# Attention block on one core: query halves taken in the other order, the opening reordered by halves, sixteen matmuls added whose results nobody reads

## What was changed

Order of the halves, of the prologue, and added matmuls.

The first half of the queries (4 steps) comes before the second (8 steps) in every unit. The prologue makes the first half's operands first, computes only the first half's row maxima of unit 0, and starts unit 0; the second half's maxima run in steps 0 to 2 of unit 0, and later units' maxima run from step 4 of the unit before to step 1 of their own. The part of the modulation that only the end needs moves into steps 3 to 5 of unit 0 and partly to GpSimd. Both key loads of a unit now wait for the last score of the unit two before. The late work on the third block of tokens moves from the tail into the last unit. Sixteen float32 matmuls `ones x tables` are put into the prologue.

```diff
-HALVES = [1, 0]
+HALVES = [0, 1]
...
-ORDER = [0, 1, 3, 2]
+ORDER = [0, 1, 2, 3]
...
-        (NU - 1, 6): [("f2", 0)], (NU - 1, 8): [("f2", 1)], (NU - 1, 11): [("weights", 0)]}
-TAIL = [("yT", 2), ("norm", 1), ("x1", 2), ("rank", 0), ("yT", 3), ("z", 2), ("x1", 3), ("z", 3),
-        ("zT", 2), ("router", 2), ("zT", 3), ("fin", 0), ("fin", 1), ("router", 3), ("f1", 2), ("compare", 1),
-        ("gelu", 2), ("f1", 3), ("f2", 2), ("gelu", 3), ("weights", 1), ("f2", 3), ("rank", 1), ("fin", 2),
-        ("fin", 3)]
+        (NU - 1, 6): [("f2", 0)], (NU - 1, 7): [("f2", 1)], (NU - 1, 8): [("yT", 2)], (NU - 1, 9): [("x1", 2)],
+        (NU - 1, 10): [("z", 2), ("weights", 0)], (NU - 1, 11): [("zT", 2), ("router", 2)]}
+TAIL = [("norm", 1), ("rank", 0), ("yT", 3), ("x1", 3), ("f1", 2), ("z", 3), ("fin", 0), ("fin", 1), ("zT", 3),
+        ("router", 3), ("gelu", 2), ("f2", 2), ("compare", 1), ("f1", 3), ("gelu", 3), ("weights", 1), ("f2", 3),
+        ("rank", 1), ("fin", 2), ("fin", 3)]
...
+EARLY_PROJ = [0, 1, 4, 5, 2, 3, 6, 7]
...
+MAX_AT = {0: (0, 2), 1: (3, 13), **{v: (NC * (v - 1) + 4, NC * v + 1) for v in range(2, NU)}}
...
+PRE = [("proj", n, 1) for n in EARLY_PROJ[:4]] + [("max", m, 0) for m in range(NM_END[0])] + \
+    [("turn", 0, 0), ("wqk", 0, 1), ("proj", 2, 1), ("proj", 3, 1)]
...
+            def load_first_s8(half):
+
+                n = slice(512 * half, 512 * half + 512)
+                sp.wait_ge(qkH_done, 2 * half + 2)
+                sp.wait_ge(qkL_done, 2 * half + 2)
+                for s, part in enumerate((0, 1, 0)):
+                    sp.dma_start(s8[s * 32:(s + 1) * 32, :, n].bitcast(F32),
+                                 q8[0:32, part::2, n].bitcast(F32)).then_inc(first_s8[half], 16)
...
             def load_keys(u, half):
                 sp.wait_ge(k_staged[half], 32 * (u + 1))
                 if u >= 2:
-                    sp.wait_ge(score_mm, 2 * (NC * (u - 2) + LAST[HALVES.index(half)] + 1))
+                    sp.wait_ge(score_mm, 2 * NC * (u - 1))
...
+            for half in HALVES:
+                load_first_s8(half)
+                store_q8(half)
+            for half in HALVES:
+                stage(0, 0, half)
+                stage(0, 1, half)
+                load_first_queries(half)
+                load_keys(0, half)
...
+            def warm(n, bank):
+
+                tile = bank_free("warm", 0, 0, bank=bank)
+                for _ in range(n):
+                    mm(tile, ones[:], tables[:, 0:512], start=True, stop=True, skip_group_check=True)
...
+            transposes(0)
+            modulation()
+            transposes(1)
+            pe.wait_ge(qkv_in, 16)
+            project_block(0)
+            project_block(1)
             pe.wait_ge(wsplit_done, 4)
...
+            warm(3, 0)
+            for n in EARLY_PROJ[:6]:
+                project(0, n)
+            warm(2, 4)
+            map_q(0, 0)
+            for n in EARLY_PROJ[6:]:
+                project(0, n)
+            warm(2, 2)
+            transposes(2)
+            transposes(3)
+            warm(1, 6)
+            map_q(0, 1)
+            project_block(2)
+            project_block(3)
+            value_map()
+            pe.wait_ge(memsets, 9)
+            for kind, n, u in PRE:
+                if kind == "max":
+                    if n == 0:
+                        warm(4, BANK[kind, n, u])
+                    max_scores(u, n)
+                elif kind == "turn":
+                    warm(1, BANK[kind, n, u])
+                    turn(u, n)
...
+            for bank in (0, 1, 2, 3):
+                content_read(bank)
+            warm(3, 0)
```

More of the change, by code:

```diff
@@ new lines, with by_step @@
+SHIFT = {2: 1}
+PREP = [(2, 0, "proj", 0), (2, 1, "proj", 1), (3, 0, "proj", 2), (3, 1, "proj", 3), (5, 0, "wqk", 0), (5, 1, "proj", 4),
+        (6, 0, "proj", 5), (6, 1, "wqk", 1), (7, 0, "proj", 6), (7, 1, "proj", 7)]
+PREP_1 = [(0, 0, "proj", 6), (0, 1, "proj", 7), (2, 0, "wqk", 1)]
+JOBS = {}
+for _u in range(1, NU):
+    for _c, _p, _kind, _n in PREP_1 if _u == 1 else PREP:
+        JOBS[(0 if _u == 1 else NC * (_u - 2) + SHIFT.get(_u, 0)) + _c, _p] = (_kind, _n, _u)
+def by_step(first, later):
+    at = {}
+    for u in range(1, NU):
+        for c, what in first if u == 1 else later:
+            at.setdefault((0 if u == 1 else NC * (u - 2) + SHIFT.get(u, 0)) + c, []).append((u, what))
+    return at
@@ new lines, with plan, act_cost @@
+COPY_STEP = [(LAST[ph] + LAG + 1) % NC for ph in range(2)]
+MODULATION = {3: [("rows", 0, 0), ("rows", 1, 0)], 4: [("rows", 2, 0)], 5: [("wo", 0, 0)]}
+def plan():
+    def act_cost(g):
+        t, c = divmod(g, NC)
+        return (G * CHUNKS[c][4] + STEP_COST + COPY_COST * (c in COPY_STEP) + HIGH_COST * len(KH_AT.get(g, ())) +
+                JOB_COST * sum((g, p) in JOBS for p in range(2)) + LATE_COST * len(LATE.get((t, c), ())))
+    maxes, turns = {}, {}
+    for v, (first, last) in MAX_AT.items():
+        items = list(range(NM_END[0] if v == 0 else 0, NM))
+        cost = [max_width(i, part) * n + MAX_COST for _, i, part, _, n in MAXES]
+        act = [act_cost(g) for g in range(first, last + 1)]
+        at, total = 0, sum(cost[m] for m in items)
+        for g in range(first, last + 1):
+            while items and (g == last or at + cost[items[0]] / 2 < total * sum(act[:g - first + 1]) / sum(act)):
+                m = items.pop(0)
+                at += cost[m]
+                maxes.setdefault(g, []).append(("max", m, v))
+                if m + 1 in NM_END:
+                    turns.setdefault(g + 1, []).append(("turn", NM_END.index(m + 1), v))
+    steps = []
+    for g in range(NC * NU):
+        t, c = divmod(g, NC)
+        mine, order = list(maxes.get(g, ())), []
+        norm = [("norm", 1, t - 1)] if c == 3 and t else [("norm", 0, t)] if c == 7 else []
+        for left, rest in ((4, [("scores", 0, t)]), (3, [JOBS.get((g, 0))] + [("scores", 1, t)]),
+                           (2, turns.get(g, []) + MODULATION.get(g, []) + [("values", 0, t)]), (1, [JOBS.get((g, 1))] + norm)):
@@ L237, in adaln_block, with evicted, roped, rope_tile @@
         O = ps[:, 6, :]
[L239 to L250, removed]
-        def proj_count(u, n):
[L254 to L264, removed]
+        def proj_count(u, n):
+            return 8 * u + (EARLY_PROJ.index(n) if u < 2 else n) + 1
+        def evicted(u, n):
+            if u == 0 and PROJ[n][1] == 0:
+                return first_ev, EARLY_PROJ.index(n) + 1
+            return proj_ev, proj_count(u, n) - 4
+        def roped(u, a, half):
+            if u == 0 and half == 0:
+                return first_rope, a + 1
+            return rope_done, 4 * u + (2 * half + a if u < 2 else 2 * a + half) - 1
+        def rope_tile(u, a, half, rot):
+            if u == 0 and half == 1:
+                return ynat[:].rearrange("p t c -> p (t c)")[:, T * rot + 512 * (1 - a):T * rot + 512 * (1 - a) + 512]
+            n = 512 * (1 - a if u < 2 else half)
+            return rope[:, rot, n:n + 512]
         x_in = [sem(f"x_in{i}") for i in range(QD)]
@@ L387, in _, with load_first_queries @@
-            for u in range(1, NU):
-                for half in HALVES:
-                    stage(u, 0, half)
+            def load_first_queries(half):
+                sp.wait_ge(q_staged[half], 32)
+                sp.dma_start(stack[0][0:SR, 0, half].bitcast(F32).rearrange("p j n -> p (j n)"),
+                             staged[0, 0, half]).then_inc(queries_in[half], 16)
+            for half in HALVES:
[6 more added lines that the diff above has]
+                load_keys(0, half)
@@ L390, in _ @@
+            for i in range(2, QD):
+                store_q8(i)
+            sp.wait_ge(q8_out[1], 32)
+            for u in range(1, NU):
+                stage(u, 0, 0)
+                if u == 1:
+                    stage(u, 1, 0)
+                    load_keys(u, 0)
+                stage(u, 0, 1)
                 if u + 1 < NU:
-                    sp.wait_ge(proj_mm, 8 * (u + 1))
-                    if u == NG - 1:
-                        sp.wait_ge(q8_out[1], 16)
                     load_s8(u + 1)
-                for half in HALVES:
-                    stage(u, 1, half)
@@ L397, in _ @@
[L397 to L400, removed]
+                if u > 1:
+                    stage(u, 1, 0)
+                    load_keys(u, 0)
+                stage(u, 1, 1)
+                load_keys(u, 1)
             od = out.rearrange("b (t p) c -> p (b t) c", p=128)
@@ L467, in projected, with q_high @@
                                      bias=bias).then_inc(proj_ev, 1)
[L469 to L470 removed]
+            def q_high(u, ph):
+                half = HALVES[ph]
                 act.wait_ge(wqk_mm, 2 * u + ph + 1)
@@ L506, in turned @@
                     act.wait_ge(row_in[half], 16 * v)
-                nc.scalar.copy(nmT[half], ps[0:8 * G, work(v - 1, "turn", ph), 0:128]).then_inc(nmT_done, 1)
```

(191 more changed lines are left out.)

450 lines of the change are left out of this document (179 added, 271 removed).

## The computation

```python
mod = (silu(c) @ wmod)                       # sa, ca, ga, sb, cb, gb
h = layernorm(x) * (1 + ca) + sa
q, k, v = split(h @ c_attn_w.T + c_attn_b)   # heads of 8
q_lat, k_lat, v_lat = q @ q2l_w.T, k @ kv2l_w.T, v @ kv2l_w.T   # 32 wide, + biases
q_lat, k_lat = rope(q_lat), rope(k_lat)
att = softmax(causal(((q_lat @ wqk_w.T + wqk_b) @ k_lat.T) * 32 ** -0.5))
x = x + ga * (heads(att @ v_lat @ l2o_w.T + l2o_b) @ cproj_w.T + cproj_b)
h = layernorm(x) * (1 + cb) + sb
# per sequence: the half of the tokens with the largest router score
w = sigmoid(h @ w_router) * is_in_top_half(h @ w_router)
x = x + gb * (h + w * (gelu(h @ W1 + b1) @ W2 + b2))
```

## Baseline

| what | value |
| --- | --- |
| median of 3 runs | 482.28 us |
| profiled execution: its own time / its span | 481.89 us / 480.0 us |
| TensorE matmul busy | 400.8 us (84%), 2354 instructions |
| VectorE busy | 310.7 us (65%) |
| ScalarE busy | 267.0 us (56%) |
| GpSimd busy | 196.3 us (41%) |
| mean granted TensorE clock | 0.911 |
| chain that ended last | PE 54%, DMA 15%, DVE 13%, ACT 6% |

### One profiled run, no edit

The page is one execution under the profiler, slowest core; times in us unless marked ns, Lnnn a source line. Parts: engine busy times, 40 slices in busy tenths (PEclk is TensorE's granted clock), DMA queues, the critical chain, the costliest instruction groups (busy, mean ns, idle before and its releaser), DMA issues.

```text
span 480.0 us, 7033 instructions
## 1 busy us (share of the span) xinstructions
PE 400.8 (84%) x2354; PEld 232.4 (48%) x2354; DVE 310.7 (65%) x671; ACT 267.0 (56%) x398; POOL 196.3 (41%) x184
## 2 busy tenths in 40 slices
PE   0884097759999999999999999999799798897595
PEld 0641064435555555455555555555454454375355
DVE  6786178926775875785787587578467841713766
ACT  2354025337657666666865766666654657823370
POOL 8000063435456377566745637556302110116600
PEclk9995555958999999999999999999999979999588
DMA  8159993693476379178547637914830000000011
GB/s 277 71 167 382 258 263 92 224 269 100 132 243 156 132 199 262 68 195 256 146 131 241 158 131 199 262 69 128 256 81 1 1 3 1 1 1 0 1 44 46
DMA packets 25890, 67.80 MB, mean 141 GB/s; under 512 B 2272, under 2 KB 7040, under 8 KB 22624
## 3 DMA queue, kind: packets, MB, share of 16 engines
q1 hardware_dynamic: 23376, 56.25, 39.0%
q10 hardware_dynamic: 2480, 11.11, 8.9%
HBM read 34.84 MB, written 30.41 MB: 136 GB/s over the span
## 4 chain that ended last, share of the span: by engine, by line
PE 54%; DMA 15%; DVE 13%; ACT 6%; issue 5%; POOL 3%; SPq 2%; ACTq 1%; DVEq 0%
PE ps L1118 14%; DMA stack<-operands 12%; PE ps L1157 10%; PE ps L1143 9%; DVE pm L825 4%; PE ps L1104 4%; ACT probs L490 3%; PE ps L1216 3%; PE ps L1207 3%; PE ps L1098 2%; PE ps L1122 2%; POOL parts L637 2%; DMA xs<-in_x 1%; PE ps L1195 1%; DMA s<-stack 1%
## 5 line engine op out<-in xcount | busy, mean ns | idle before, releaser
L825 DVE TENSOR_REDUCE pm<-ps 128x1 f32<-128x512 f32 (+3 forms) x304 | 192.1, 659 | 92.1 <-PE ps L1122 69.9
L490 ACT ACTIVATE probs<-ps 128x1024 f32<-128x1024 f32 (+1 forms) x192 | 152.0, 811 | 80.6 <-PE ps L1143 80.0
L1118 PE MATMUL ps<-stack 96*128 96x512 f32 (+3 forms) x384 | 140.4, 414 | 30.6 <-DMA stack<-operands 21.3
L1143 PE MATMUL ps<-stack 128*128 128x512 f32 (+3 forms) x384 | 116.6, 389 | 2.4 <-ACT probs L490 2.0
L1118 PEld LDWEIGHTS ps<-stack 96*128 96x128 f32 x384 | 72.1, 203 | 94.9 <-issue 77.3
L628 POOL TENSOR_TENSOR rope<-rope,tables 128x512 f32<-128x512 f32 x56 | 71.0, 1277 | 99.7 <-ACT rope L466 99.7
L671 POOL TENSOR_SCALAR_AFFINE_SELECT probs<-probs 128x512 f32<-128x512 f32 x64 | 40.6, 635 | 150.4 <-ACT probs L490 150.4
L1157 PE MATMUL ps<-probs,vu 128*32 128x512 f32 (+3 forms) x768 | 82.4, 502 | 5.0 <-ACT oc L521 5.0
L1143 PEld LDWEIGHTS ps<-stack 128*128 128x128 f32 x384 | 68.1, 197 | 17.9 <-issue 8.5
L466 ACT ACTIVATE rope<-ps,consts 128x512 f32<-128x512 f32 x64 | 43.3, 686 | 32.7 <-PE ps L1098 32.4
L1122 PE MATMUL ps<-maskb,identb 128*128 128x128 bf16 (+2 forms) x176 | 47.6, 270 | 0.0
(11 more groups left out here) (134 smaller groups left out, 371.9 us busy)
## 6 DMA issues: line engine op xcount, KB each, us to landing
operands<-parts SPq DMA_DIRECT2D x32, 512.0 KB, 2.8
stack<-operands SPq DMA_DIRECT2D x20, 768.0 KB, 9.2
stack<-operands ACTq DMA_DIRECT2D x12, 768.0 KB, 7.6
operands<-parts SPq DMA_DIRECT2D x32, 256.0 KB, 3.3
s<-q_scratch SPq DMA_DIRECT2D x21, 256.0 KB, 4.4
q_scratch<-stack SPq DMA_DIRECT2D x2, 2048.0 KB, 9.5
xs<-in_x SPq DMA_DIRECT2D x4, 256.0 KB, 7.1
tables<-in_tables SPq DMA_DIRECT2D x1, 1024.0 KB, 10.2
```

The costliest lines, as they stand in the source:

```text
L490: nc.scalar.activation(probs[:, c % RING, 2 * pair:2 * pair + 2, 0:w], E[pair][:, :, 0:w], ACT.Exp).then_inc(exp_done, 1)
L825: nc.vector.tensor_reduce(pm[v % 2][:, i // 4, i % 4, j:j + heads, part], ps[:, work(t, "max", m), 0:heads * w].rearrange("p (j n) -> p j ...
L1118: ins = mm(bank[:, j, :], st[0:SR, 0, i // 4, j0 + j, 128 * (i % 4):128 * (i % 4) + 128], st[0:SR, 1, part, j0 + j, 0:w], start=True, stop ...
L1143: ins = mm(E[pair][:, n, 0:w], st[:, 1, k // 4, j, 128 * (k % 4):128 * (k % 4) + 128], st[:, 0, q, j, off:512], start=True, stop=True)
```

## On the chip

Slower: a run takes 7.3% more time than it did.

The changed kernel is slower: its time is 1.073 times that of the kernel before, with a 95% interval of 1.062 to 1.083 (median 515.6 us against 482.1 us). The profiled execution took 513.96 us and has a span of 512.2 us.

A forecast was written before the change was run, and what follows sets the result against it. TensorE was taken to set the pace inside the units. Unit 0 about 40 us earlier, less 18 us given back, plus 4 us in the tail, less 3 us for matmuls: gain about 23 us, time 459 us, between 446 and 470 us.

The forecast's parts named there:

- Inside the units TensorE sets the pace: In the units: TensorE is the limit, busy 48.13 of 50 us at full clock from 200 to 250 us.
- The strongest way to the other side: In six units: keys load late, TensorE stands 4 us each, 24 us eat the gain, time about 483 us.
- The clock: In the prologue: any clock raised by the added matmuls counts as part of its shortening, with no size of its own.
- First row maxima near 47 us, unit 0 near 64 us, 40 us earlier: In the prologue: maxima start near 47 us instead of 60, so unit 0 starts about 40 us earlier.
- 18 us given back in unit 0: In unit 0's first three steps: 27 moved groups of maxima cost 18 us of VectorE time, all counted as lost.
- 4 us gained in the tail: In the tail: the late work on the third block leaves it, where TensorE often waits, adding 4 us of gain.
- 3 us lost by the sixteen added matmuls: Sixteen added matmuls fill waits; 3 us is subtracted from the gain for those that run over.

## Review

### Why the prediction was wrong

The main cause of the slower time is a new deadline in every unit. With the first half of the queries first, the maxima of the second half end in step 1 of their own unit and their row is wanted at step 4. TensorE stood there 11.2 us in six units, and stretches at half clock came with it. With that row loaded early from other data, and all other work left in place, units 1 to 6 took 254.0 us instead of 272.0 and the kernel 501.1 us, and the ratio to the kernel before fell from 1.073 to 1.038: about half of the loss. Of the rest, 7 to 10 us lie in the last unit and the tail, and some 13 us stay open.

- *Inside the units TensorE sets the pace, and the sum has no term for them, as if the change acted on the prologue and the tail alone.* This is the step that failed. Units 1 to 5 grew from 200.3 to 226.4 us. The pace of 40.0 us per unit came from an order in which nothing made TensorE stand longer than 0.64 us in those units, and the change rewrote that order: a path of 6.1 us, from the turning of the maxima to their row in place, now has 4.3 us of TensorE's work beside it.
- *The strongest way to the other side* (keys that load late make TensorE stand) was looked for in the right place, the boundary of the halves with its four short steps, with a price of 4 us in six units and a time of 483 us. The operand was the wrong one: keys were named, and the trace shows no wait of note on them in the units after; it was the row, with 1.1 to 2.7 us. The waits themselves came to less than that price, 11.2 us in six units. Units 1 to 6 grew by 23.4 us together, close to the 24 us that this way priced; that is luck, as about half of it came by the lower clock and by parts that stay open, and not by the wait.
- *The clock* was left out of the sum for the units. In units 1 to 7, 34 us ran at half clock, 6.8 us before. With the early row it was 13.7 us. A wait of 1.7 us put into each unit of the old kernel made it some 17.5 us slower and brought half-clock stretches into two of the five units that had none. The page "TensorE: Matmul & The Clock Gate" of the Trainium skill says in its Part 1, on the clock gate, that "the default state is throttled, and activity releases the throttle"; the trace agrees so far as the stretches at half clock in units 2, 4 and 6 begin at about half a microsecond or less after the end of the wait for the row (at 192.7, 284.8 and 377.0 us), but units 1 and 5 have the same wait and keep the full clock.
- *First row maxima near 47 us, unit 0 near 64 us, 40 us earlier.* The operands were there at 50.9 us, but the maxima began at 61.4 us and the first exponential came at 75.2 us, 25 us earlier than before. TensorE takes its list in order, and ahead of the maxima stood the projections of the third and fourth block, those of unit 1 and four added matmuls (4.9 us). This term was too large by 15 us: 11 us because only the arrival of the operands was timed and not the list, and 4 us because the first scores of the kernel before were read at 105 us from the chain that ended last, where the trace has them at 98.4 us and their exponential at 100.3 us.
- *18 us given back in unit 0.* Unit 0 grew by 18.6 us. The size was right in part by luck, as not all of it is the row maxima: 5.7 us of it is a wait of TensorE for the inputs of unit 2's projections to be read back from memory.
- *4 us gained in the tail, by moving the late work on the third block of tokens into the last unit.* The last unit and the tail became 15 us longer together, 101.7 instead of 86.5 us. With that work put back behind the last unit they took 91.8 us in the profile, and the kernel 509.2 us. By the timeline, the second product of one block now stands ahead of the ranking's comparison in TensorE's list, waits 4.5 us for ScalarE and then runs 6.2 us; the comparison's input is ready 10 us before. The order of these two alone was not tried.
- *3 us lost by the sixteen added matmuls.* Without them the ratio is 1.059, with an interval that overlaps that of the changed kernel: the prologue is 3.3 us shorter and unit 0 is 3.8 us longer. They neither helped nor hurt by an amount that the runs can tell.

What stays open: with the early row and the late work put back the kernel is still 1.028 times the old one (494.3 us). Units 1 to 6 take 255 us there instead of 248.5, and unit 7 takes 50.2 instead of 43.2. And why the granted clock differs between units with the same wait isn't settled: two unread matmuls in each wait left 20.5 us at half clock and 513.2 us. The changed kernel's scores contract 98 rows instead of 128, and with 128 again it had 17 us at half clock and took 514.6 us; whether these rows account for a part of what is left was not tried together with the early row.

### What to carry to other kernels

When a change reorders the work to shorten a prologue, list for every operand of the steady part when it is made and when it is first wanted, in the new order; a path of 6 us beside 4 us of work is a wait in each unit, and eight units outweigh one prologue. Time a prologue by the order of the engine's list as well as by the arrival of data. Moving work away from a place to meet a deadline can cost more than the deadline: with the maxima ended two steps sooner the row was in time and the kernel took 554.7 us.

### What the runs showed of the hardware

- The lower clock can cost far more than the idle time tells. With the row maxima packed into eight steps instead of ten, TensorE's idle time in units 1 to 7 rose by 3.6 us (34.0 to 37.6), its time at half clock from 34 to 95.6 us, and the units took 32 us longer. Four steps in which TensorE is busy for 13.05 of 14.50 us by the records were granted a share of 0.65; the same four steps of another unit ran at full clock, busy for 8.97 of 11.70 us. Why they differ is not shown.
- Stretches at half clock also begin without a wait of a microsecond in the 10 us before them: at 257.5 us in the changed kernel, and twice in the kernel with the early row. The longest waits there are 0.7 us.
- A load of 16 KB between two tiles of the chip's own memory kept its consumer waiting until 4.4 us after its issue (328.57 to 332.93), and 3.7 to 5.0 us in the six units of the changed kernel in which TensorE stood for it. The page "DMA: Bandwidth & Descriptors" of the Trainium skill, in its section on the anatomy of one DMA, gives a fixed part of about 2 us, fitted on another issuing path. The time here is about twice that, and for a plan the measurement decides; the DMA engines were busy to a share of 0.76 from 328.5 to 333 us, and the run does not separate the load's own time from its time behind others.
